# Row stores on ScalarE's queue, paired reads, and new instruction orders in an attention and mixture-of-experts layer

## The edit

ScalarE's list takes the eight row stores, each after the wait for its own unit's "gm"; SyncE's list has only reads, and then w1 and w2. A read of units 0 and 1 is still one unit; units 2 and 3, 4 and 5, 6 and 7 are read together, so that one transfer brings 64 partitions of two units, after both units' stores have landed: 10 reads where there were 16. w1, which was issued right behind the first inputs, comes behind the last read, ahead of w2. All engines' lists are in a new order. In TensorE's list "warm" goes from 23 matmuls to 16, "fill6" from 16 to 18 and "fill7" from 9 to 6, so 40 in all where there were 48; "k" moves ahead of the first "G", and "v" ahead of the fifth. In VectorE's list (not shown) "pblk" changes place with the second "ln1", and the second layer norm and the adds are interleaved anew; GpSimd's list (not shown) changes two places.

```diff
--- before.py
+++ after.py
@@ -37,52 +37,51 @@
 L_WV, L_ONES, L_WO, L_WG, L_ORDER, L_OTHERS, L_BG, L_END = 0, 128, 192, 320, 328, 336, 344, 352
-UNITS = [(0, 1), (1, 2), (2, 3), (3, 4), (4, 5), (5, 6), (6, 7), (7, 8)]
 PE_ORDER = [
-    ("warm", 13), ("xT", 0), ("pos", 0), ("warm", 1), ("q", 0), ("xT", 1), ("G", 0), ("G", 1), ("warm", 1),
-    ("q", 1), ("k", 0), ("xT", 2), ("G", 2), ("G", 3), ("warm", 2), ("q", 2), ("warm", 3), ("G", 4), ("G", 5),
-    ("warm", 3), ("G", 6), ("v", 0), ("G", 7), ("S", 0), ("fill6", 2), ("S", 1), ("fill6", 5), ("S", 2),
-    ("fill6", 3), ("S", 3), ("fill6", 1), ("T", 0), ("fill6", 3), ("T", 1), ("S", 4), ("fill6", 2), ("PV", 0),
-    ("T", 2), ("fill7", 5), ("proj", 0), ("S", 5), ("T", 3), ("fill7", 4), ("PV", 1), ("S", 6), ("S", 7), ("T", 4),
-    ("x2T", 0), ("proj", 1), ("gate", 0), ("T", 5), ("U", 0), ("PV", 2), ("U", 1), ("T", 6), ("ohT", 0), ("T", 7),
-    ("x2T", 1), ("pick", 0), ("pick", 1), ("proj", 2), ("gate", 1), ("U", 2), ("PV", 3), ("U", 3), ("ohT", 1),
-    ("Y", 0), ("x2T", 2), ("pick", 2), ("proj", 3), ("pick", 3), ("gate", 2), ("Y", 1), ("U", 4), ("Y", 2),
-    ("ohT", 2), ("U", 5), ("pick", 4), ("x2T", 3), ("Y", 3), ("gate", 3), ("U", 6), ("Y", 4), ("ohT", 3),
-    ("pick", 5), ("U", 7), ("pick", 6), ("Y", 5), ("pick", 7), ("Y", 6), ("Y", 7),
+    ("warm", 13), ("xT", 0), ("pos", 0), ("warm", 1), ("q", 0), ("xT", 1), ("k", 0), ("G", 0), ("q", 1), ("xT", 2),
+    ("G", 1), ("warm", 1), ("G", 2), ("warm", 1), ("G", 3), ("q", 2), ("v", 0), ("G", 4), ("G", 5), ("fill6", 2),
+    ("G", 6), ("fill6", 1), ("G", 7), ("fill6", 2), ("S", 0), ("S", 1), ("fill6", 6), ("S", 2), ("fill6", 2),
+    ("S", 3), ("T", 0), ("fill6", 2), ("T", 1), ("fill6", 3), ("PV", 0), ("S", 4), ("fill7", 4), ("proj", 0),
+    ("S", 5), ("T", 2), ("T", 3), ("S", 6), ("fill7", 2), ("PV", 1), ("T", 4), ("S", 7), ("T", 5), ("x2T", 0),
+    ("proj", 1), ("gate", 0), ("U", 0), ("PV", 2), ("T", 6), ("T", 7), ("ohT", 0), ("U", 1), ("proj", 2),
+    ("x2T", 1), ("pick", 0), ("pick", 1), ("gate", 1), ("PV", 3), ("U", 2), ("ohT", 1), ("Y", 0), ("pick", 2),
+    ("x2T", 2), ("proj", 3), ("Y", 1), ("gate", 2), ("U", 3), ("U", 4), ("ohT", 2), ("pick", 3), ("Y", 2),
+    ("x2T", 3), ("U", 5), ("gate", 3), ("pick", 4), ("Y", 3), ("U", 6), ("pick", 5), ("U", 7), ("ohT", 3), ("Y", 4),
+    ("pick", 6), ("Y", 5), ("pick", 7), ("Y", 6), ("Y", 7),
 ]
 DVE_ORDER = [
...
 ]
 ACT_ORDER = [
-    ("xTe", 0), ("qv", 0), ("xTe", 1), ("qu", 0), ("qu", 1), ("qv", 1), ("kblk", 0), ("xTe", 2), ("qv", 2),
-    ("kblk", 1), ("qu", 2), ("kblk", 2), ("kblk", 3), ("val", 0), ("exp", 0), ("exp", 1), ("pT", 0), ("pT", 1),
-    ("exp", 2), ("pT", 2), ("exp", 3), ("pT", 3), ("exp", 4), ("x2e", 0), ("exp", 5), ("pT", 4), ("pT", 5),
-    ("exp", 6), ("exp", 7), ("ohe", 0), ("x2e", 1), ("pT", 6), ("pT", 7), ("gelu", 0), ("ohe", 1), ("gelu", 1),
-    ("x2e", 2), ("gelu", 2), ("gelu", 3), ("ohe", 2), ("x2e", 3), ("gelu", 4), ("ohe", 3), ("gelu", 5), ("gelu", 6),
+    ("xTe", 0), ("qv", 0), ("qu", 0), ("xTe", 1), ("kblk", 0), ("qv", 1), ("store", 0), ("xTe", 2), ("qu", 1),
+    ("store", 1), ("qv", 2), ("store", 2), ("store", 3), ("kblk", 1), ("kblk", 2), ("store", 4), ("kblk", 3),
+    ("store", 5), ("qu", 2), ("val", 0), ("store", 6), ("store", 7), ("exp", 0), ("exp", 1), ("pT", 0), ("pT", 1),
+    ("exp", 2), ("exp", 3), ("pT", 2), ("pT", 3), ("exp", 4), ("exp", 5), ("pT", 4), ("x2e", 0), ("pT", 5),
+    ("exp", 6), ("exp", 7), ("pT", 6), ("pT", 7), ("ohe", 0), ("x2e", 1), ("gelu", 0), ("ohe", 1), ("gelu", 1),
+    ("x2e", 2), ("gelu", 2), ("ohe", 2), ("gelu", 3), ("x2e", 3), ("gelu", 4), ("gelu", 5), ("ohe", 3), ("gelu", 6),
     ("gelu", 7),
 ]
 POOL_ORDER = [
...
 ]
 SP_ORDER = [
-    ("load", 0), ("store", 0), ("store", 1), ("store", 2), ("store", 3), ("shift", 0), ("shift", 1), ("shift", 2),
-    ("store", 4), ("store", 5), ("shift", 3), ("store", 6), ("shift", 4), ("store", 7), ("shift", 5), ("shift", 6),
-    ("shift", 7), ("load", 1),
+    ("shift", 0), ("shift", 1), ("shift", 2), ("shift", 3), ("shift", 4), ("load", 0), ("load", 1),
 ]
 LN_TILES = ((0, 1), (1, 2), (2, 4))
+READS = ((0, 1), (1, 2), (2, 4), (4, 6), (6, 8))
 CHUNKS = ((0, 1, 0, 4), (0, 1, 4, 8), (1, 2, 0, 4), (1, 2, 4, 8), (2, 3, 0, 4), (2, 3, 4, 8), (3, 4, 0, 4), (3, 4, 4, 8))
@@ -221,19 +220,15 @@
                     dst, src, done = ((w1, w1_in, "w1_in"), (w2, w2_in, "w2_in"))[n]
                     sp.dma_start(dst[:], src).then_inc(S[done], 16)
                     continue
-                first, last = UNITS[n]
-                if what == "store":
-                    sp.wait_ge(S["gm"], last)
-                    sp.wait_ge(S["zero_g"], 1)
-                    sp.dma_start(g_dram[first:last].rearrange("u p c -> p u c"), g_sb[:, first:last, :])\
-                      .then_inc(S[f"g_out{first}"], 16)
-                elif what == "shift":
-                    sp.wait_ge(S[f"g_out{first}"], 16)
+                if what == "shift":
+                    first, last = READS[n]
+                    for u in range(first, last):
+                        sp.wait_ge(S[f"g_out{u}"], 16)
                     for bp in range(2):
                         rows = g_dram[first:last, 64 * bp:64 * bp + 64, 0:W]
                         skew = bass.AP(rows.tensor, rows.offset + T - 1,
                                        [[GROW - 1, T], [128 * GROW, last - first], [1, W]])
-                        sp.dma_start(bd[64 * bp:64 * bp + 64, first:last, :], skew).then_inc(S[f"bd{first}"], 16)
+                        sp.dma_start(bd[64 * bp:64 * bp + 64, first:last, :], skew).then_inc(S[f"bd{n}"], 16)
             for n in range(NT):
                 sp.wait_ge(S["y"], n + 1)
                 sp.dma_start(o_t[n], y[:, n, :]).then_inc(S["out"], 16)
@@ -338,6 +333,10 @@
                         act.activation(of_pair[r, :, :, h2 * DK:(h2 + 1) * DK],
                                        val_ps[r, :, :, :].rearrange("p b (u q) d -> p (b u) q d", u=2), ACT.Copy)\
                            .then_inc(S["val"], 1)
+                elif what == "store":
+                    act.wait_ge(S["gm"], n + 1)
+                    act.wait_ge(S["zero_g"], 1)
+                    act.dma_start(g_dram[n], g_sb[:, n, :]).then_inc(S[f"g_out{n}"], 16)
                 elif what == "exp":
                     act.wait_ge(S["sub"], u + 1)
                     act.activation(sc[:, u, :, :], sc[:, u, :, :], ACT.Exp, scale=SCALE).then_inc(S["prob"], 1)
@@ -399,7 +398,7 @@
                     dve.tensor_tensor(any_key[:, 2:3], any_key[:, 0:1], any_key[:, 1:2], ALU.mult).then_inc(S["any"], 1)
                 elif what == "add":
                     dve.wait_ge(S["S_ps"], u + 1)
-                    group = [a for a, b in UNITS if a <= u < b][0]
+                    group = [g for g, (a, b) in enumerate(READS) if a <= u < b][0]
                     dve.wait_ge(S[f"bd{group}"], 32)
                     for h in range(HU):
                         bank, at = ps[:, 2 * (u % 2) + h // HG, :], T * (h % HG)
```

More of the change, by code:

```diff
@@ L37 @@
 L_WV, L_ONES, L_WO, L_WG, L_ORDER, L_OTHERS, L_BG, L_END = 0, 128, 192, 320, 328, 336, 344, 352
-UNITS = [(0, 1), (1, 2), (2, 3), (3, 4), (4, 5), (5, 6), (6, 7), (7, 8)]
 PE_ORDER = [
[6 rows of a table removed]
-    ("x2T", 1), ("pick", 0), ("pick", 1), ("proj", 2), ("gate", 1), ("U", 2), ("PV", 3), ("U", 3), ("ohT", 1),
[3 rows of a table removed]
[6 rows of a table added]
+    ("x2T", 1), ("pick", 0), ("pick", 1), ("gate", 1), ("PV", 3), ("U", 2), ("ohT", 1), ("Y", 0), ("pick", 2),
[3 rows of a table added]
 ]
 DVE_ORDER = [
[L54 to L58, removed]
[3 rows of a table removed]
+    ("stats1", 0), ("stats1", 1), ("ln1", 0), ("stats1", 2), ("ln1", 1), ("pblk", 0), ("ln1", 2), ("gm", 0),
@@ new lines @@
+    ("gm", 1), ("gm", 2), ("gm", 3), ("gm", 4), ("gm", 5), ("gm", 6), ("gm", 7), ("any", 0), ("add", 0), ("add", 1),
+    ("add", 2), ("add", 3), ("rden", 0), ("att", 0), ("add", 4), ("x1", 0), ("add", 5), ("bn2", 0), ("add", 6),
+    ("aggr2", 0), ("rden", 1), ("ln2", 0), ("att", 1), ("add", 7), ("x1", 1), ("top", 0), ("key", 0), ("bn2", 1),
+    ("first", 0), ("aggr2", 1), ("oh", 0), ("rden", 2), ("att", 2), ("ln2", 1), ("x1", 2), ("bn2", 2), ("aggr2", 2),
+    ("top", 1), ("key", 1), ("first", 1), ("oh", 1), ("rden", 3), ("ln2", 2), ("att", 3), ("x1", 3), ("bn2", 3),
@@ L62 @@
+    ("aggr2", 3), ("top", 2), ("key", 2), ("first", 2), ("oh", 2), ("ln2", 3), ("top", 3), ("y", 0), ("key", 3),
+    ("first", 3), ("oh", 3), ("y", 1), ("y", 2), ("y", 3),
 ]
 ACT_ORDER = [
-    ("xTe", 0), ("qv", 0), ("xTe", 1), ("qu", 0), ("qu", 1), ("qv", 1), ("kblk", 0), ("xTe", 2), ("qv", 2),
-    ("kblk", 1), ("qu", 2), ("kblk", 2), ("kblk", 3), ("val", 0), ("exp", 0), ("exp", 1), ("pT", 0), ("pT", 1),
-    ("exp", 2), ("pT", 2), ("exp", 3), ("pT", 3), ("exp", 4), ("x2e", 0), ("exp", 5), ("pT", 4), ("pT", 5),
@@ L72 @@
```

(2 more changed lines are left out.)

## The program it belongs to

```python
# x: (64, 64, 128), ctx: (64, 64, 128), 16 heads of 8
def left_shift(x):                       # (..., L, M + L) -> (..., L, M)
    L = x.shape[-2]; M = x.shape[-1] - L
    flat = x.reshape(x.shape[:-2] + (-1,))
    idx = 2 * L - 1 + arange(L)[:, None] * (M + L - 1) + arange(M)[None, :]
    return where(arange(M)[None, :] - arange(L)[:, None] <= M - L, flat[..., idx], 0)

def xattn(q, k, v, mask):
    qh, kh, vh = heads(q @ w_q), heads(k @ w_k), heads(v @ w_v)
    ph = heads(sinusoidal_pe(128, 2 * s)[::-1] @ w_p)
    ac = einsum('bhtd,bhsd->bhts', qh + b_u, kh)
    bd = left_shift(einsum('bhtd,hmd->bhtm', qh + b_v, ph))
    attn = softmax(where(mask, (ac + bd) / sqrt(8), -inf))
    return einsum('bhts,bhsd->bthd', attn, vh).reshape(b, t, 128) @ w_o

def ffn(x):                              # 8 experts, the best one is taken
    idx = argmax(softmax(x @ Wg + bg), -1)
    h = gelu(einsum('th,ehi->tei', x, W1) + b1)
    y = einsum('tei,eih->teh', h, W2) + b2
    return take_along_axis(y, idx[:, None, None], 1)[:, 0]

x = x + xattn(layernorm(x), ctx, ctx, mask)
out = x + ffn(layernorm(x))
```

## The kernel as it stood

| what | value |
|---|---|
| time, median of 3 runs | 63.16 us (63.15 to 64.55) |
| the profiled execution, its own time | 63.49 us |
| span of that execution on the slowest core | 61.7 us (all cores 60.0 to 61.7) |
| mean granted TensorE clock, each core | 0.999 to 1.000 |
| TensorE busy, matmul | 55.5 us (90%), 618 instructions |
| VectorE busy | 33.2 us (54%) |
| ScalarE busy | 24.8 us (40%) |
| GpSimd busy | 23.8 us (39%) |
| the chain that ended last, by engine | TensorE 80%, DMA 10%, VectorE 3% |

### Its profile

One profiled execution on the slowest core, in us unless ns is written; L12 is line 12 of the kernel. 1 busy time (PEld: TensorE's weight loads), 2 busy tenths in 40 slices (PEclk: granted clock), 3 DMA queues, 4 the chain that ended last, 5 costly groups with the idle time before them and its releaser, 6 DMA issues.

```text
span 61.7 us, 1727 instructions; the slowest of 8 cores (60.0 to 61.7 us)
## 1 busy us (share of the span) xinstructions
PE 55.5 (90%) x618; PEld 38.5 (62%) x618; DVE 33.2 (54%) x207; ACT 24.8 (40%) x50; POOL 23.8 (39%) x37
## 2 busy tenths in 40 slices
PE   3999209999999999999999989999999999999950
PEld 1244106554463235647457469989899999999930
DVE  0054087781839697405996999985764810500110
ACT  0901203819643044552442077239948014044300
POOL 6945048888991647620095154600300300000000
PEclk9999999999999999999999999999999999999999
DMA  0677881359999988867882000000000010020101
GB/s 0 202 142 118 210 341 68 142 208 346 110 193 304 281 261 168 257 145 227 93 291 93 8 5 11 5 0 0 11 0 0 0 43 0 0 53 0 37 6 43
DMA packets 4696, 6.82 MB, mean 111 GB/s; under 512 B 752, under 2 KB 2256, under 8 KB 4688
## 3 DMA queue, kind: packets, MB, share of 16 engines
q1 hardware_dynamic: 4400, 6.45, 39.2%
q10 hardware_dynamic: 288, 0.27, 1.3%
HBM read 4.29 MB, written 2.42 MB: 109 GB/s over the span
## 4 chain that ended last, share of the span: by engine, by line
PE 80%; DMA 10%; DVE 3%; ACT 1%; SPq 1%; issue 1%
PE ps L603 13%; PE ps L628 12%; DMA x_in<-in_x 10%; PE ps L538 8%; PE ps L553 7%; PE ps L471 6%; PE ps L516 6%; PE ps L566 4%; PE ps L467 4%; PE ps L475 3%; PE ps L614 3%; PE ps L572 3%; PE ps L531 3%; PE ps L504 2%; PE ps L498 1%; SPq L213 1%
## 5 line engine op out<-in xcount | busy, mean ns | idle before, releaser
L295 POOL TENSOR_TENSOR sc<-sc,top_s 128x512 f32<-128x512 f32 x8 | 8.3, 1042 | 11.5 <-DVE top_s L406 11.5
L406 DVE CUSTOM_DVE_ANT_0 sc<-ps,bd 128x64 f32<-128x64 f32 x64 | 10.0, 220 | 1.0 <-DMA bd<-shifted_rows 0.3
L603 PE MATMUL ps<-x2T,w 128*128 128x128 f32 x64 | 9.0, 283 | 0.0
L628 PE MATMUL ps<-w,hm 128*128 128x128 f32 x64 | 8.6, 280 | 0.0
L467 PE MATMUL ps<-warm 128*128 128x512 bf16 x23 | 7.6, 462 | 1.0 <-POOL warm L244 1.0
L603 PEld LDWEIGHTS ps<-x2T,w 128*128 128x128 f32 x64 | 7.8, 192 | 0.2
L628 PEld LDWEIGHTS ps<-w,hm 128*128 128x128 f32 x64 | 7.8, 192 | 0.0
L388 DVE TENSOR_TENSOR g_sb<-ps,po 128x512 f32<-128x512 f32 x8 | 5.3, 689 | 3.4 <-PE ps L516 3.4
L343 ACT ACTIVATE sc<-sc 128x512 f32<-128x512 f32 x8 | 5.0, 626 | 5.2 <-POOL sc L295 5.2
L346 ACT ACTIVATE probT<-ps 128x512 f32<-128x512 f32 x8 | 4.7, 597 | 4.8 <-PE ps L553 4.8
L410 DVE RECIPROCAL rden<-ps 128x128 f32<-128x128 f32 x4 | 3.8, 956 | 3.6 <-PE ps L572 3.5
(11 more groups left out here) (84 smaller groups left out, 83.0 us busy)
## 6 DMA issues: line engine op xcount, KB each, us to landing
shifted_rows<-g_sb SPq DMA_DIRECT2D x8, 264.0 KB, 3.1
bd<-shifted_rows SPq DMA_DIRECT2D x16, 128.0 KB, 3.7
w<-in_w SPq DMA_DIRECT2D x2, 512.0 KB, 7.0
k_in<-in_kin SPq DMA_DIRECT2D x1, 320.0 KB, 6.9
out<-y SPq DMA_DIRECT2D x4, 64.0 KB, 1.6
lt<-in_late SPq DMA_DIRECT2D x1, 176.0 KB, 6.6
fr<-in_front ACTq DMA_DIRECT2D x1, 131.0 KB, 3.1
x_in<-in_x SPq DMA_DIRECT2D x2, 64.0 KB, 3.0
```

The lines of the kernel that those rows point to most:

```text
L295: pool.tensor_tensor(sc[:, u, :, :], sc[:, u, :, :], top_s[:, u, :].unsqueeze(2).broadcast_to([128, HU, T]), ALU.subtract)\
L406: dve.tensor_tensor_reduce(sc[:, u, h, :], bank[:, at:at + T], bd[:, u, T * h:T * h + T], 1.0, -3.0e38, ALU.add, ALU.max, top_s[:, u, h:h ...
L603: pe.matmul(hid_ps[n % 4][:, at:at + cols], w1[:, e * D:(e + 1) * D], x2T[:, t0:t1, :].rearrange("k t c -> k (t c)"), start=(e == e0), sto ...
L628: pe.matmul(y_ps[t % 2], hm[:, t, e, :], w2[:, e * D:(e + 1) * D], start=(e == 0), stop=False)
```

## Expected

The prediction took TensorE's own list to bound the kernel. Its terms, -1.7 us for dropped fills and +0.4 us for new TensorE waits, summed to -1.3 us, from 63.16 to 61.9 us, range 60.6 to 63.4 us.

## Timing with the edit

New time over old: 1.068, so slower.

The changed kernel takes 68.17 us (median of 4 executions, 66.97 to 68.99) where the kernel before takes 63.16 us beside it: a ratio of 1.068, 95% interval 1.052 to 1.084. It is slower by 5 to 8%. In each of the four executions one to three cores ran at a mean clock of 0.921 to 0.948, and all others at 0.997 or more.

The account below looks back on a forecast made before the run.

Parts of the forecast that it names:

- TensorE's own list bounds the kernel: Whole kernel: TensorE's work is 80% of the chain that ended last, and fill matmuls stand on it like real work.
- 8 fills at 0.22 us, 1.7 us off the path: TensorE's list: dropping 8 of 48 fill matmuls saves 1.7 us, if each step's data comes early enough.
- The last reads should be issued 3 to 4 us earlier: SyncE's queue: without stores between them, and with 10 reads for 16, the last reads go out some 3 to 4 us earlier.
- 0.4 us for waits of TensorE that open there: First units: units 2 and 3 wait for both stores and a larger transfer; TensorE's added waits cost 0.4 us.
- ScalarE pays for the stores; if an issue takes 0.8 us, 64.3 us: ScalarE's queue: eight issues at about 0.4 us fit into 4.0 us idle; at 0.8 us each, about 64.3 us total.
- The way to the slower side that was named: ScalarE: eight issues take 6.4 us, 2.4 us beyond idle time, so TensorE waits; about 64.3 us; slower by over 2%: 0.11.
- w1 behind the reads costs nothing: SyncE's queue: w1 leaves at about 25 us, is needed after 35 us, and so costs nothing.

## Looking back

### Why the prediction was wrong

The main cause: the read of units 2 and 3 in one transfer, behind stores that now have a queue of their own, came about 4 us later (the add of unit 2, the third add, started at 26.0 us by the median against 22.0 us). TensorE stood up to 1.90 us for it, and on the core that waited longest the clock then fell to half for some 7 us, which cost 3.4 us; in each of the four executions one to three cores fell to a mean clock of 0.921 to 0.948. With six more fill matmuls ahead of the wait, and the read as late as in the changed kernel, no core fell in four executions, and the kernel took 64.55 us in place of 68.17 us. With every unit read by itself, and nothing else undone, three of four executions took 62.50 to 63.85 us.

There is a second part, which the transfers do not explain. In the fourth execution with single reads one core fell to 0.923 (68.25 us). With the new instruction lists and all of the old traffic, one core fell to 0.92 in two of four executions (67.52 and 67.81 us), and none of the 14 executions of the kernel before that ran beside these fell below 0.973. So, as far as these few executions tell, the new lists, with 8 fills fewer and a new order, made the clock easier to lose, and the late read made the loss regular. What idle time came ahead of the falls without the late read was not traced.

Step by step:

- "TensorE's own list bounds the kernel." Right for the kernel before (80% of the chain), and it was taken as given for the kernel after. There the chain was 56% TensorE and 27% DMA. A list that bounds a kernel has some slack against its inputs, and this slack was what the sum needed and did not have.
- "8 fills at 0.22 us, 1.7 us off the path." The removed fills gave nothing that could be measured where every unit was read by itself: ratio 0.990, with 1.000 inside the interval, and spans 0.4 us shorter by the median (60.1 against 60.4 us). On the changed kernel's undisturbed cores the span was even about 1 us longer than before (median 61.7 us against 60.4 and 60.8 us). The likely reason, not tested by itself, is that part of the fills had stood in time that TensorE would have waited anyway. That the fills might also keep the clock up had no place in the sum.
- "The last reads should be issued 3 to 4 us earlier." This was the wrong read to look at. The last one was done being issued at 27.65 us on the slowest core, 0.5 us earlier than the 28.1 us before. And the read that TensorE waits for first is that of unit 2.
- "0.4 us for waits of TensorE that open there." This is the step that failed. The prediction said that units 2 and 3 wait for both stores and for a larger transfer, and gave this next to no size. On the slowest core the store of unit 3 took 4.79 us to land and the read of the pair 7.51 us, 12.3 us together; on the slowest core before, that store took 2.7 us and the slower of unit 2's two reads 4.2 us. The wait was 1.90 us, and what followed it, the half clock, was in no term: 3.4 us.
- "ScalarE pays for the stores; if an issue takes 0.8 us, 64.3 us." The way to the slower side that was named did not occur. The 3.18 us of four stores on SyncE, from which the 0.8 us came, were mostly waits for VectorE's results: each issue in it took 0.33 us. An issue took 0.33 us on ScalarE too, so eight took 2.6 us, and ScalarE still stood idle 3.00 us ahead of the first exponential.
- "w1 behind the reads costs nothing." Right as far as the traces go: its issue came at 27.7 us at the latest, transfers of w1 and w2 took 5.7 us to land, and no core's TensorE waited for it.

How two parts made a late read together, all with the new lists: the third add started at 22.5 us with the old traffic, at 22.5 us with pairs alone (stores on SyncE), at 23.9 us with the stores in their own queue alone, and at 26.0 us with both (medians of eight cores). The traces split this further. The slower read of unit 2, or of units 2 and 3 together, is the second one, that of partitions 64 to 127; the table has when it was issued and how long it took to land, and how long the store of unit 3 took (us, lowest / median / highest of eight cores).

| stores issued by | reads | second read issued | second read to landing | store of unit 3 to landing |
|---|---|---|---|---|
| SyncE | pairs | 16.5 / 17.0 / 20.6 | 4.2 / 5.0 / 5.6 | 2.0 / 2.2 / 3.0 |
| ScalarE | single | 16.7 / 17.7 / 18.1 | 5.9 / 6.2 / 6.8 | 4.1 / 4.3 / 5.5 |
| ScalarE | pairs | 18.6 / 19.5 / 20.3 | 5.4 / 6.1 / 7.5 | 4.1 / 4.7 / 5.4 |

So the doubled bytes show no cost: a read of 128 KB took as long there as one of 256 KB, though the pair was issued later, when more of the stores had landed. The pair lost by its later issue, 1.8 us by the median, since it waits for unit 3's store. And with the stores in their own queue both the store of unit 3 (4.7 against 2.2 us) and the read (6.1 against 5.0 us) took longer to land, as stores and reads now run beside each other: the stores of units 2 and 3 beside the reads of units 0 and 1, those of units 4 to 7 beside the pair. On the slowest core, for 1.3 us from 19.4 us on, the moment in which the pair's two reads were issued, only the stores' queue (q10) moved data (the DMA queues from 19.4 to 20.7 us: packets, MB, share of 16 engines):

```profile
DMA packets 254, 0.48 MB, mean 367 GB/s; under 512 B 28, under 2 KB 28, under 8 KB 254
## 3 DMA queue, kind: packets, MB, share of 16 engines
q10 hardware_dynamic: 254, 0.48, 104.3%
```

Four stores of 264 KB, of units 4 to 7, had been issued between 16.5 and 19.1 us; none of them is needed before the pair is. A part of this is that a read takes time to begin: the first ones, issued at 13.16 us, moved nothing before 14 us. But here the reads' queue stood until after 21 us. The kernel with pairs and all stores on SyncE holds the stores of units 4 to 7 back until the pair's read is issued, and there the read took 5.0 us by the median. But it moves the stores of units 2 and 3 ahead of the first reads as well, so how much of the 7.51 us is the backlog of later stores, and how much an earlier one, is not shown.

The Trainium skill, "DMA: Bandwidth & Descriptors", section "Issuing engines are not separate DMA queues", says that transfers issued by several engines run on the same 16 DMA engines and interleave, and that issuing from more of them saves only the time of the issue. The trace agrees in that the issues left SyncE and no transfer became faster: by the medians above the store of unit 3 went from 2.2 to 4.7 us and the pair's read from 5.0 to 6.1 us. The same page of the Trainium skill, section "Rules for kernel authors", advises to coalesce many small transfers into one large one, and calls those under 64 KB mostly overhead. The reads joined here were of 128 KB; joined, they took no longer to land at the same place (6.1 against 6.2 us), but they had to be issued 1.8 us later, and that is how the joining made the read late.

The Trainium skill, "TensorE: Matmul & The Clock Gate", section "HAM oscillation — how this bites in real kernels", tells of kernels in which a wait for a DMA throttles the array, so that the work behind the wait runs slowly too. The trace agrees: 1.90 us of waiting, then a granted clock of 0.60 and 0.54 over 8 us. With the six extra fills, which cut the wait to 0.53 us, no core's clock fell in four executions, which links the two, though the same fills also make up for most of the eight that were taken out.

What stays open: why the clock fell on some cores and not on others. Waits of 1.04 and 1.12 us at the same place left it at 1.00, and so did one of 1.87 us at 37 us in the kernel with only the first pair undone. Nor is it known why the new lists with the old traffic lost the clock in two executions of four.

### What to carry to other kernels

When transfers are merged or moved to another queue, follow the first piece that a consumer needs, not the last: its new start is the landing of the latest of the merged inputs, and it shares the DMA engines with pieces that nobody waits for yet. Where TensorE is full and its clock is at the upper level, a new wait has a second price. Put it into the sum as a case of its own, for every core, since the slowest core alone sets the time. Fill matmuls that look like plain cost on the chain may be what covers a wait; take them out only where the trace has the inputs ready early. And look at every core's clock in every execution: the new lists alone had two good executions and two with a fallen clock, which one profile does not show.

### What the runs showed of the hardware

- One store's issue took 0.33 us on ScalarE; the reads' issues on SyncE took 0.60 us by the median.
- Six fill matmuls (1.3 us of added work) ahead of the wait made the kernel 3.6 us faster than the changed one, with every core's clock at 0.997 or more in four executions; the changed kernel had a core at 0.921 to 0.948 in each of four.
- A wait of 1.90 us was followed by some 7 us at half clock on one core, in an execution in which seven other cores, with waits of 0 to 1.12 us at that place, kept the full clock.
- For the third add, with the new lists: stores in their own queue cost 1.4 us, paired reads nothing, and both together 3.5 us.
- At the same place in the list, beside the same stores, reads of 128 KB and of 256 KB took the same time to land (6.2 and 6.1 us by the medians of eight cores).
